# Ranks by a running sum of the marks over a pair's tiles and two matrix products; state products turned by one instruction

## What was changed

The marks are laid out by bin, and inside a bin by tile, with a zero column in front of and behind the eight tiles. A new prefix sum on DVE over these 28 x 10 columns (`going` holds 0 at the start of each bin, so that the sum starts anew) gives in `sofar` how many marks this partition has had in the tiles up to each one. PE then makes the ranks by two products of 252 columns: `before` with the marks, and `allones` with `sofar` shifted by one tile. The second product waits for the sum. The products by cosine and sine of both state products become one instruction of 1024 columns over two neighbouring banks, and so do those of `run`; the reading of ranks follows the new layout.

```diff
--- before.py
+++ after.py
@@ -193,11 +193,15 @@
         def sems(name, n):
             return [sem(f"{name}{i}") for i in range(n)]
 
-        bank = [ctx.enter_context(nc.psum_tensor(f"bank{i}", [P, 512], F32)) for i in range(8)]
-        ps_xT, ps_x1T, ps_b1, ps_b2, ps_r, ps_misc, ps_sh, ps_sy = bank
+        def ps(name, banks):
+            return ctx.enter_context(nc.psum_tensor(name, [P, banks * 512], F32))
+
+        states = ps("states", 2)
+        ps_xT, ps_x1T, ps_r, ps_misc, ps_sh, ps_sy = (ps(f"bank{i}", 1) for i in range(6))
+        ps_b1, ps_b2 = (states[:, i * 512:(i + 1) * 512] for i in range(2))
         ps_lg = ps_misc[:, 0:PT * E]
         ps_rank = ps_misc[:, PT * E:PT * E + (PT + 1) * NB]
-        ps_t, ps_h, ps_y = (ps_x1T, ps_xT), (bank[2:4], bank[4:6]), bank[6:8]
+        ps_t, ps_h, ps_y = (ps_x1T, ps_xT), ((ps_b1, ps_b2), (ps_r, ps_misc)), (ps_sh, ps_sy)
 
         cst = sb("cst", [P, where["from_turned"][1]])
         rtab = sb("rtab", [P, where["grid"][1]])
@@ -240,8 +244,8 @@
         uT = [sb(f"uT{i}", [P, GT]) for i in range(3)]
         scan = sb("scan", [P, 3 * GT])
         z1, z2, run = (scan[:, i * GT:(i + 1) * GT] for i in range(3))
-        hc = [sb(f"hc{i}", [P, GT]) for i in range(2)]
-        hs = [sb(f"hs{i}", [P, GT]) for i in range(2)]
+        hcs = [sb(f"hcs{i}", [P, 2, GT]) for i in range(2)]
+        hc, hs = ([hcs[i][:, k, :] for i in range(2)] for k in range(2))
         pay = sb("pay", [P, NT + 1, ROW])
         x1T = sb("x1T", [P, T + P])
         hsb = [sb(f"hsb{i}", [P, HB, 2 * P]) for i in range(2)]
@@ -265,9 +269,11 @@
         rc = sb("rc", [P, 6, PT])
         w12 = sb("w12", [P, PT, 2])
         swap = sb("swap", [P, PT], I32)
-        chosen = [sb(f"chosen{i}", [P, PT + 1, NB], BF16) for i in range(2)]
-        rank = sb("rank", [P, PT, NB])
-        hrank = sb("hrank", [P, PT, NB])
+        chosen = [sb(f"chosen{i}", [P, NB, PT + 2], BF16) for i in range(2)]
+        sofar = [sb(f"sofar{i}", [P, NB, PT + 2], BF16) for i in range(2)]
+        going = sb("going", [P, NB, PT + 2], BF16)
+        rank = sb("rank", [P, NB, PT])
+        hrank = sb("hrank", [P, NB, PT])
         carry = sb("carry", [P, 2, NB])
         slots = sb("slots", [P, PT])
         sidx = sb("sidx", [P, NT], U32)
@@ -309,8 +315,8 @@
             sem(n) for n in ("xT_ps", "uT_sb", "b_ps", "z_sb", "run_sb", "rot_sb", "r_ps"))
         stats, aggr, mv_sb, pow_sb, rstd_sb, x1_sb, x1T_ps, x1T_sb, pre_sb = (
             sem(n) for n in ("stats", "aggr", "mv_sb", "pow_sb", "rstd_sb", "x1_sb", "x1T_ps", "x1T_sb", "pre_sb"))
-        lg_ps, lg_sb, lgs_sb, ex_sb, route, bins_sb, w9_sb, w9T_ps, w9T_sb, meta_sb = (
-            sem(n) for n in ("lg_ps", "lg_sb", "lgs_sb", "ex_sb", "route", "bins_sb", "w9_sb", "w9T_ps", "w9T_sb", "meta_sb"))
+        lg_ps, lg_sb, lgs_sb, ex_sb, route, bins_sb, sofar_sb, w9_sb, w9T_ps, w9T_sb, meta_sb = (
+            sem(n) for n in ("lg_ps", "lg_sb", "lgs_sb", "ex_sb", "route", "bins_sb", "sofar_sb", "w9_sb", "w9T_ps", "w9T_sb", "meta_sb"))
         rank_ps, rank_sb, hrank_sb, slots_sb, slot_sb = (
             sem(n) for n in ("rank_ps", "rank_sb", "hrank_sb", "slots_sb", "slot_sb"))
         sh_ps, sh_sb, sy_ps, xs_sb, scattered, scattered_last = (
@@ -561,11 +567,10 @@
                 if j == 0:
                     pe.wait_ge(set_pool, 6)
                 pe.wait_ge(bins_sb, j + 1)
-                c = chosen[j % 2]
-                mm(ps_rank, before[:, :], c[:, :, :].rearrange("p t e -> p (t e)"), start=True, stop=False)
-                for t in range(PT):
-                    last = mm(ps_rank[:, (t + 1) * NB:(PT + 1) * NB].rearrange("p (t e) -> p t e", e=NB), allones[:, :],
-                              c[:, t, :].unsqueeze(1).to_broadcast([P, PT - t, NB]), start=False, stop=t == PT - 1)
+                ps = ps_rank.rearrange("p (e t) -> p e t", e=NB)
+                mm(ps, before[:, :], chosen[j % 2][:, :, 1:], start=True, stop=False)
+                pe.wait_ge(sofar_sb, j + 1)
+                last = mm(ps, allones[:, :], sofar[j % 2][:, :, 0:PT + 1], start=False, stop=True)
                 last.then_inc(rank_ps, 1)
 
             def turned_weights(j):
@@ -813,7 +818,9 @@
             pool.memset(pay[:, 0:NT, I_AT + 1:G_AT], 0.0)
             pool.memset(allones[:, :], 1.0)
             for v in range(2):
-                pool.memset(chosen[v][:, PT, :], 0.0)
+                pool.memset(chosen[v][:, :, 0:PT + 2:PT + 1], 0.0)
+            pool.memset(going[:, :, 1:], 1.0)
+            pool.memset(going[:, :, 0], 0.0)
             pool.memset(lgx[:, :, E + 1], 0.0)
             pool.memset(w9[:, :, E], 1.0)
             pool.memset(pay[:, 0:NT, G_AT + E:ROW], 0.0).then_inc(set_pool, 1)
@@ -1061,13 +1068,12 @@
                 n *= 2
             assert links[0] == TAB
 
-            cos2 = power[:, 0, :].unsqueeze(1).to_broadcast([P, SPG, SEQ])
-            sin2 = power[:, 1, :].unsqueeze(1).to_broadcast([P, SPG, SEQ])
+            turns = power[:, :, :].unsqueeze(2).to_broadcast([P, 2, SPG, SEQ])
             per_e = [P, PT, E]
-            per_bin = [P, PT, NB]
-
-            def seqs(a):
-                return a.rearrange("p (s t) -> p s t", s=SPG)
+            per_bin = [P, NB, PT]
+
+            def both(a):
+                return a.rearrange("p (k s t) -> p k s t", k=2, s=SPG)
 
             def in_turns(*chains):
                 chains = list(chains)
@@ -1078,9 +1084,7 @@
 
             def rotated(g):
                 dve.wait_ge(b_ps, g + 1)
-                TT(seqs(z1), seqs(ps_b1[:, :]), cos2, ALU.mult)
-                yield
-                TT(seqs(z2), seqs(ps_b2[:, :]), sin2, ALU.mult).then_inc(z_sb, 1)
+                TT(both(scan[:, 0:2 * GT]), both(states[:, :]), turns, ALU.mult).then_inc(z_sb, 1)
                 yield
                 dve.wait_ge(z_sb, g + 1)
                 for q in range(SPG):
@@ -1090,9 +1094,8 @@
                 yield
                 dve.wait_ge(run_sb, g + 1)
                 reused(dve, r_ps, g - 1)
-                TT(seqs(hc[g % 2][:, :]), seqs(run), cos2, ALU.mult)
-                yield
-                TT(seqs(hs[g % 2][:, :]), seqs(run), sin2, ALU.mult).then_inc(rot_sb, 1)
+                run2 = run.rearrange("p (s t) -> p s t", s=SPG).unsqueeze(1).to_broadcast([P, 2, SPG, SEQ])
+                TT(hcs[g % 2][:, :, :].rearrange("p k (s t) -> p k s t", s=SPG), run2, turns, ALU.mult).then_inc(rot_sb, 1)
                 yield
 
             def moments(g):
@@ -1128,7 +1131,10 @@
                 return routed[0]
 
             keys = routing("key").unsqueeze(1).to_broadcast(per_e)
-            codes = routing("codes").unsqueeze(1).to_broadcast(per_bin)
+            codes = routing("codes").unsqueeze(2).to_broadcast(per_bin)
+
+            def flat(a):
+                return a[:, :, :].rearrange("p e t -> p (e t)")
 
             def over_e(a):
                 return a.unsqueeze(2).to_broadcast(per_e)
@@ -1182,8 +1188,12 @@
                 yield
                 dve.wait_ge(route, k)
                 reused(dve, rank_ps, j - 1)
-                TT(chosen[j % 2][:, 0:PT, :], codes, rc[:, 3, :].unsqueeze(2).to_broadcast(per_bin),
+                TT(chosen[j % 2][:, :, 1:PT + 1], codes, rc[:, 3, :].unsqueeze(1).to_broadcast(per_bin),
                    ALU.is_equal).then_inc(bins_sb, 1)
+                yield
+                dve.wait_ge(bins_sb, j + 1)
+                dve.tensor_tensor_scan(flat(sofar[j % 2]), flat(going), flat(chosen[j % 2]), 0.0,
+                                       op0=ALU.mult, op1=ALU.add).then_inc(sofar_sb, 1)
                 yield
 
             def weigh(j):
@@ -1218,16 +1228,16 @@
 
             def slotted(j):
                 dve.wait_ge(rank_ps, j + 1)
-                ps = ps_rank.rearrange("p (t e) -> p t e", e=NB)
-                TT(rank[:, :, :], ps[:, 0:PT, :], carry[:, j % 2, :].unsqueeze(1).to_broadcast(per_bin), ALU.add)
-                yield
-                TT(carry[:, 1 - j % 2, :], ps[:, PT, :], carry[:, j % 2, :], ALU.add).then_inc(rank_sb, 1)
+                ps = ps_rank.rearrange("p (e t) -> p e t", e=NB)
+                TT(rank[:, :, :], ps[:, :, 0:PT], carry[:, j % 2, :].unsqueeze(2).to_broadcast(per_bin), ALU.add)
+                yield
+                TT(carry[:, 1 - j % 2, :], ps[:, :, PT], carry[:, j % 2, :], ALU.add).then_inc(rank_sb, 1)
                 yield
                 dve.wait_ge(rank_sb, j + 1)
-                TT(hrank[:, :, :], chosen[j % 2][:, 0:PT, :], rank[:, :, :], ALU.mult).then_inc(hrank_sb, 1)
+                TT(hrank[:, :, :], chosen[j % 2][:, :, 1:PT + 1], rank[:, :, :], ALU.mult).then_inc(hrank_sb, 1)
                 yield
                 dve.wait_ge(hrank_sb, j + 1)
-                dve.reduce_sum(slots[:, :], hrank[:, :, :], AX).then_inc(slots_sb, 1)
+                dve.reduce_sum(slots[:, :], hrank[:, :, :].rearrange("p e t -> p t e"), AX).then_inc(slots_sb, 1)
                 yield
```

## The computation

```python
Bu = jnp.einsum('bsd,nd->bsn', u, B_w)
def step(h, bu_t):                       # h turned in the Fourier basis, plus the input
    Wh = jnp.fft.ifft(lambdas * jnp.fft.fft(h)).real
    return (Wh + bu_t,) * 2
_, hs = jax.lax.scan(step, h0, jnp.swapaxes(Bu, 0, 1))
y = jnp.einsum('sbn,dn->bsd', hs, C_w) + D * u
x = layernorm(u + y)

router_probs = softmax(x @ router_w + router_b)
topk_probs, topk_idx = jax.lax.top_k(router_probs, 2)
weights = zeros_like(router_probs).at[arange(T)[:, None], topk_idx].add(topk_probs)
shared_out = gelu(x @ sw1 + sb1) @ sw2 + sb2
h1 = gelu(einsum('td,edh->teh', x, rw1) + rb1)
expert_out = einsum('teh,ehd->ted', h1, rw2) + rb2
out = layernorm(x + shared_out + einsum('ted,te->td', expert_out, weights))
```

## The kernel as it stood

| | before |
|---|---|
| median of 3 runs | 341.33 us (341.01 to 341.84) |
| the profiled execution's own time | 341.73 us |
| its span in the trace | 339.9 us |
| PE busy | 324.4 us, 95% |
| PEld busy | 298.4 us, 88% |
| DVE busy | 259.2 us, 76% |
| ACT busy | 194.0 us, 57% |
| POOL busy | 214.1 us, 63% |
| share of PE in the chain that ended last | 86% |

### Its profile

One profiled execution on the slowest core, in us unless ns is written; L12 is line 12 of the kernel. 1 busy time (PEld: TensorE's weight loads), 2 busy tenths in 40 slices (PEclk: granted clock), 3 DMA queues, 4 the chain that ended last, 5 costly groups with the idle time before them and its releaser, 6 DMA issues.

```text
span 339.9 us, 9063 instructions
## 1 busy us (share of the span) xinstructions
PE 324.4 (95%) x2558; PEld 298.4 (88%) x2558; DVE 259.2 (76%) x993; ACT 194.0 (57%) x546; POOL 214.1 (63%) x242
## 2 busy tenths in 40 slices
PE   4999999999999999999999999999999999999990
PEld 3577888899888899899998999999999999999990
DVE  4898998998989899877668666566656645878782
ACT  2223564548565354758455577777785666666650
POOL 3112124666776767267776477787887777677776
PEclk9999999999999999999999999999999999999996
DMA  6939973322221111012289989999863114766311
GB/s 166 313 115 326 317 240 103 119 98 98 81 82 50 51 68 66 3 49 99 101 265 269 303 273 322 305 303 286 259 178 119 53 53 117 190 188 195 97 41 39
DMA packets 42146, 54.38 MB, mean 160 GB/s; under 512 B 5434, under 2 KB 29844, under 8 KB 42100
## 3 DMA queue, kind: packets, MB, share of 16 engines
q1 hardware_dynamic: 35316, 36.80, 37.1%
q0 software_dynamic: 6416, 16.88, 14.1%
q10 hardware_dynamic: 368, 0.13, 0.1%
HBM read 33.28 MB, written 20.50 MB: 158 GB/s over the span
## 4 chain that ended last, share of the span: by engine, by line
PE 86%; DVE 7%; POOL 2%; issue 2%; ACT 1%; DMA 1%; ACTq 0%; POOLq 0%
PE bank L773 21%; PE bank L749 20%; PE bank L609 9%; PE bank L592 8%; PE bank L610 4%; PE bank L513 3%; PE bank L556 3%; PE bank L514 3%; PE bank L529 3%; PE bank L528 3%; PE bank L541 2%; PE bank L504 1%; PE bank L731 1%; DVE scan L1088 1%; DVE st L1109 1%
## 5 line engine op out<-in xcount | busy, mean ns | idle before, releaser
L1017 ACT ACTIVATE hid<-bank,wb 128x128 f32<-128x128 f32 x256 | 73.3, 369 | 24.0 <-PE bank L749 20.4
L773 PE MATMUL bank<-w2all,hid 128*128 (+1 forms) x620 | 82.6, 276 | 0.2
L850 POOL DMA_INDIRECT slot_rows<-pay,sidx x64 | 66.5, 1039 | 20.3 <-issue 18.0
L773 PEld LDWEIGHTS bank<-w2all,hid 128*128 128x128 f32 x620 | 75.5, 192 | 1.5 <-issue 1.3
L872 POOL DMA_INDIRECT out_dram<-pay x64 | 64.3, 1004 | 18.0 <-issue 15.2
L749 PE MATMUL bank<-x1T,wb 128*128 128x128 f32 x512 | 67.8, 275 | 0.0
L749 PEld LDWEIGHTS bank<-x1T,wb 128*128 128x128 f32 x512 | 62.2, 192 | 0.2 <-issue 0.2
L841 POOL TENSOR_TENSOR rstd<-ve,half 128x4 f32<-128x4 f32 x16 | 17.5, 1095 | 59.1 <-DVE nm L1120 59.1
L609 PE MATMUL bank<-s,hsb 128*128 128x128 f32 x256 | 40.1, 279 | 0.0
L1476 DVE SCALAR_TENSOR_TENSOR pay<-bank,pay 128x128 f32<-128x128 f32 (+1 forms) x51 | 17.8, 348 | 24.2 <-PE bank L773 22.3
L609 PEld LDWEIGHTS bank<-s,hsb 128*128 128x128 f32 x256 | 34.9, 191 | 1.2 <-issue 0.3
(11 more groups left out here) (201 smaller groups left out, 618.1 us busy)
## 6 DMA issues: line engine op xcount, KB each, us to landing
wb<-pair_weights SPq DMA_DIRECT2D x64, 258.0 KB, 4.0
pay<-slot_rows SPq DMA_DIRECT2D x37, 136.0 KB, 3.6
xg<-in_L_attn_u_dram SPq DMA_DIRECT2D x16, 256.0 KB, 3.5
pair_weights<-wall SPq DMA_DIRECT2D x2, 903.0 KB, 8.1
pair_weights<-wall SPq DMA_DIRECT2D x2, 774.0 KB, 10.6
pair_weights<-wall SPq DMA_DIRECT2D x2, 645.0 KB, 8.9
pair_weights<-wall SPq DMA_DIRECT2D x2, 516.0 KB, 7.7
wall<-in_L_ffn_rw_dram SPq DMA_DIRECT2D x8, 128.0 KB
```

What stands on the lines that cost most here:

```text
L773: last = mm(ps_y[v][:, k * P:(k + 1) * P], hid[v][:, k, b, :], w, start=b == 0, stop=b == HB - 1)
L850: pool.indirect_dma_start(rows_d, bass.IndirectOffsetOnAxis(ap=sidx[:, t:t + 1], axis=0), row(t).bitcast(I32), None).then_inc(scattered if ...
L1017: last = act.activation(hid[v][:, k, b, :], ps_h[v][k][:, b * P:(b + 1) * P], ACT.Gelu, bias=w[:, HID + b:HID + b + 1])
```

## Expected

The prediction took PE to bound the kernel, with DVE close behind. Removing 2.8 us of PE time, less 0.6 us of stalls and 0.2 us lost later, gains 2.0 us: 339.3 us, range 338.0 to 341.2.

## Measured

New time over old: 1.0067, so slower.

The changed kernel takes 343.27 us (median of 8 runs, 343.04 to 344.44), the kernel before 341.50 us (8 runs beside them, 340.5 to 342.3). The ratio is 1.0067 with a 95% interval of 1.0047 to 1.0086: slower by 0.7%, where 0.6% faster was forecast, and outside the range of 338.0 to 341.2 us. The span of the profiled execution grew from 339.9 to 342.2 us.

The account below looks back on a forecast made before the run.

Parts of the forecast that it names:

- PE sets the time, so PE time removed comes off the end: PE, busy 40.00 of 40.00 us, sets the time; removed PE time shortens the run unless new DVE work makes PE wait.
- The saving of 0.35 us a pair: Rank products on PE: 0.57 us a pair falls to about 0.22 us, removing 2.8 us over eight pairs.
- The size of the running sum: New prefix sum on DVE over 280 elements: 0.75 us each, 6.0 us over eight pairs.
- What the merges give back: Merged cosine and sine products on DVE: 0.07 us for each of 32 merges, 2.2 us in all.
- It fits, barely: DVE gains 0.5 us of work a pair, and has some 1.3 us idle a pair to take it.
- The stall for the sum: PE's wait for the running sum before the second rank product: 0.1 us in six pairs, none in first and last.
- The strongest way to the other side: Sum lands late, stalling PE 0.6 us a pair; DVE at its limit adds its own: about 343.0 us; slower had chance 0.08.
- the forecast gain of 2 us: Whole kernel: 2.8 us of PE time removed, less 0.6 us of stalls and 0.2 us lost later, is 2.0 us.

## Looking back

### Why the prediction was wrong

**The main cause.** In every second group a gelu that PE needs from ACT is tight: in the kernel before it was there only 0.35 us ahead of its use, as the gelu ended at 103.74 us, PE's product started at 104.14 us and could have started 0.05 us behind the gelu's end. The change makes this gelu start 0.79 us later, and two groups take 20.50 us instead of 20.04 us. What makes it late is the order on DVE. With the merged products the router's chain has two turns less among them, so DVE issues its second maximum behind a product of 1.22 us; it starts 5.64 us behind the group's state products instead of 4.58 us, and on ACT the exp, a table load and the gelu follow it. With the merged products alone, and no running sum, the maximum starts at 5.63 us, the gelu at the same 7.94 us, and the kernel took 343.94 us.

A second cause lies hidden under the first and is nearly as large. The running sum, with its layout, gives DVE 1.0 us more to do in two groups, so DVE comes late to the moments and the norm ahead of the gelu starts 0.49 us later. In the changed kernel this isn't on the chain that ended last, as the exp waits another 0.31 us for the maximum; with the running sum, its layout and its rank products alone it is, the norm starts 0.72 us later, and the kernel took 343.51 us. With both changes it took 343.27 us, with neither 341.3 us: they don't add up, since both end in the same wait.

**"PE sets the time, so PE time removed comes off the end."** This step failed. PE was busy for 40.00 us of 40.00, but the path from the state products over DVE and ACT back to PE, which the prediction put at nothing, stood 0.35 us behind it. The saving of 0.35 us a pair was real: with the rank products moved behind the shared layer, where nothing held them up, two of them took 0.24 us instead of 0.57 us. But it lies in front of the product that needs the gelu. It would just have used up the slack had the gelu come as early as before; with the gelu 0.79 us later it became waiting. In the run with the moved rank products PE's wait for the sum was gone between 60 and 140 us and the wait for the gelu was 2.1 us there; the kernel took 344.46 us.

**The size of the running sum.** 0.75 us was expected for one sum over 280 elements, 0.74 us measured.

**What the merges give back.** The term was right for the instruction and wrong for the chain. 0.07 us for each of 32 merges was expected, 0.28 us a pair. A merged product does hold DVE for 1.14 us up to the next instruction, where the two took 1.21 us. But the router's steps depend on each other: between two long products a step takes some 0.13 us (98.28 to 98.41 us before the change), one right behind another they start 0.26 us apart. In the group in which router and state products are interleaved, the same work, from the first state product to the second equality's maximum, took 4.37 us before (97.67 to 102.04 us) and 4.48 us with the merges alone (118.66 to 123.14 us); only in the other group 0.13 us were won. With the merges alone DVE held two groups for 19.20 us, 19.24 us before: 0.04 us, not 0.28 us, and in the same trace the product of marks and ranks was 0.09 us shorter (1.39 us, 1.48 us before), which isn't the merges' doing.

**"It fits, barely."** This step failed too. The 1.3 us of a pair in which no instruction ran on DVE (37.43 us of 40 busy) were taken for room. Only 0.80 us of them was waiting for PE; the rest was short gaps between dependent instructions, which no other work fills in a fixed order. Beside the merges, the new work took 1.0 us (20.20 us held with the whole change, 19.20 us with the merges alone): 0.66 us from the sum's start to the next instruction's, some 0.1 us for it to wait for the marks, and 0.17 us because the reduction to slots reads the new layout in steps of eight elements (0.56 us, 0.39 us before), which the prediction left out. As the merges' 0.28 us weren't there either, the 0.5 us of net work was really 1.0 us, on 0.8 us of room.

**The stall for the sum.** The prediction allowed 0.1 us a pair; it was 0.38 us. The marks were forecast 0.14 us sooner and came 0.13 us later (7.49 us behind the group's state products, 7.36 us before), and the sum started another 0.03 us behind them. It looks like the culprit, being the largest new wait on PE, but it isn't: with the sum computed and never waited for, and nine products in place of two, the kernel still took 344.14 us, against 341.08 us for the kernel before.

**The strongest way to the other side** named the late sum and gave 343.0 us, close to the 343.27 us measured, but mostly by luck: the sum took 0.74 us in every pair, never longer, and PE's wait for it wasn't the cause. Only its last clause, that a DVE at its limit adds its own, met the second cause.

**What the order costs.** With only two turns of the router's chain taken away between products of the kernel before, nothing merged or added, the kernel took 344.33 us. The Trainium skill, page "Perfetto Trace Analysis", section "Optimizing Scalar/DVE Operations", says that where the vector or scalar engine isn't saturated but causes bubbles on others, breaking up instructions may let work complete sooner. By that, the trace agrees: the unmerged products let the router's steps through between their halves, so that the maximum came ahead of the second two and the exp didn't wait; with the merged ones it waited 0.95 us.

**What stays open.** With the maximum ahead of the merged product over the prefix sums, the changed kernel took 342.67 us, 0.6 us less, but two groups still took 20.47 us: once the order is mended, the full DVE sets the pace; from 97.9 to 116.6 us the chain that ended last then stays on DVE. How much of this is the sum and how much the slower reduction in the new layout (0.17 us a pair) wasn't separated. No kernel was run in which DVE has both the old order and the old amount of work with two rank products on PE, so the forecast gain of 2 us by PE's products alone was never seen and isn't shown to be reachable.

### What to carry to other kernels

A saturated engine is the bottleneck only as far as its slack to the next one: before pricing work that is taken off it, read at what time each of its inputs is ready and at what time it is used. The gain is no more than the smallest of these differences, and the change must not make that input later: here a slack of 0.35 us met a delay of 0.79 us. Room on a second engine is what it waits for another engine, not all of its idle share; gaps between dependent instructions aren't room. And merging two instructions also takes away the place between them: if a chain on which a third engine waits was threaded through it, its step moves behind the whole merged instruction. The chain that ended last shows which of several delays decides; a table of delays by itself doesn't.

### What the runs showed of the hardware

The product of marks and ranks (128x224) takes 0.39 us at best (at 173.06 us before the change, while POOL issues a scatter) and 1.47 to 1.48 us where POOL runs its own 128x512 product; it then ends shortly after POOL's instruction, here of the changed kernel (109.10 + 1.27 and 109.14 + 1.47 us):

```profile
109.10 1.27 POOL L839 TENSOR_TENSOR pay<-xg,skip 128x512 f32<-128x512 f32 x1
```

```profile
109.14 1.47 DVE L1237 TENSOR_TENSOR hrank<-chosen,rank 128x224 f32<-128x224 bf16 x1
110.65 0.56 DVE L1240 TENSOR_REDUCE slots<-hrank 128x8 f32<-128x224 f32 x1
111.24 0.32 DVE L1243 CAST sidx<-slots 128x8 uint32<-128x8 f32 x1
111.32 1.22 DVE L1087 TENSOR_TENSOR scan<-states,power 128x1024 f32<-128x1024 f32 x1
```

It is so in the kernel before as well, so it isn't part of the difference, but in the four pairs between 60 and 140 us it takes 1.1 us each from the engine that turned out to be full; in the other four the product took 0.39 us. The Trainium skill, page "SBUF — State Buffer", says in the section "Who interferes with whom" that a DVE instruction with two SBUF inputs contends with a GpSimd instruction that reads SBUF, and in the section "Summary: rules for kernel authors" that the second one to issue blocks until the first finishes. The trace agrees, with 1.09 us of delay; no run here moved either of the two.

In these pairs the conversion behind the reduction is shown as 0.32 us after the change and 0.17 us before, but the next instruction starts 0.08 us behind it in both (111.24 to 111.32 us here): not every longer instruction in the records holds its engine longer.
